# Moving the odd directions' x_proj into the next batch's scans, with new places for stores, table loads and gate banks

### What does this kernel compute?

```python
# block 1, on the group-normed x
xz = in_proj_w @ x                       # 96 -> 2*192
xx, z = split(xz);  z1 = gelu(z)         # z1: the gates
xx = gelu(depthwise_conv3x3(xx) + conv_b)
xs = stack([x_hw, x_wh, x_hw[::-1], x_wh[::-1]])   # x_wh (odd directions): transposed image
x_dbl = einsum('bkdl,kcd->bkcl', xs, x_proj_w)     # per direction: dt, B, C
delta = softplus(dt_w @ dts + dt_b)
h = h * exp(delta * A) + delta * u * B ;  y = sum_n h * C      # scan over L, 16 states
out = out_proj_w @ (layernorm(y_all) * z1)
x = x + out
# block 2, on the group-normed x
q, k, v = split(depthwise_conv3x3(w_qkv @ x))      # q, k normed per head
x = x + w_proj @ softmax(q k^T / sqrt(12)) v
```

### Which lines change?

The odd directions' x_proj of the batch two ahead leaves the end of the back and is done in six stretches of the next scan phase, one chunk in each, in the bank of the state sums at step 16; its copy goes through xd_stage, and the store of the transposed u goes there too. k's three parts are stored at the end of the back, q's at the entry of the next batch. VectorE's, ScalarE's and TensorE's orders in the qkv part are rearranged. ScalarE's Gelu and ln/exp tables are loaded by hand ahead of groups of work, no longer around every chunk. The gates alternate between banks 4/6 and 5/7. The load of input chunk c+2 is issued before the rows and scan inputs of the next batch. The diff, cut:

```diff
-FRONT_SUMS = (6, 9, 12, 15, 17)
-NORM_AT = {(2, 1, 6): 0, (3, 1, 3): 1, (4, 1, 0): 2, (4, 1, 5): 3}
+FRONT_SUMS = (6, 11, 15, 17)
+NORM_AT = {(2, 1, 6): 0, (3, 1, 7): 1, (5, 0, 0): 2, (5, 0, 4): 3}
+ODD_AT, ODD_FIRST = 16, 1
...
+        def odd_chunk(att, more, i):
+            return i - ODD_FIRST if att and more and 0 <= i - ODD_FIRST < CHUNKS else None
... sync: front_chunks
-                    if 3 <= c + 1 < CHUNKS:
-                        load_chunk(fb, c + 1)
                     front_step(fb, c + 1, 20)
                     front_step(fb, c + 1, 23)
+                    if 3 <= c + 2 < CHUNKS:
+                        load_chunk(fb, c + 2)
                     if between is not None:
                         between(c)
-                front_step(fb, CHUNKS + 1, 5)
... sync: stretch
+                    if odd_chunk(ab is not None, more, i) is not None and t == ODD_AT + 3:
+                        store_odd_scan(b + 1, odd_chunk(ab is not None, more, i))
+                    if ab is not None and more and i in (NS - 1, NS) and t == 14:
+                        store_u_odd(b + 1, i - NS + 1)
... sync: enter
-                for o, r in ((0, 0), (1, 0), (0, 1), (1, 1), (0, 2), (1, 2)):
-                    store_part(b - 1, o, r)
+                for r in range(3):
+                    store_part(b - 1, 1, r)
... sync: back
                     front_chunks(fb, between)
-                    for i in range(CHUNKS):
-                        store_odd(fb, i)
...
+                for r in range(3):
+                    store_part(b, 0, r)
... scalar: front_part, after the two Gelus
-                    act.preload_act_table_set(LN_EXP_TABLES)
... scalar: stretch
+                    if scan and odd_chunk(att, more, kk * NS + q) is not None and t == ODD_AT:
+                        project_out(b + 1, CHUNKS + odd_chunk(att, more, kk * NS + q), BANK_Y)
... scalar: gates
-                        act.activation(zg[0][:, piece(c)], bank(5), ACT.Gelu)
-                        act.activation(zg[1][part, cols], ps[part, 7, 0:PC], ACT.Gelu).then_inc(s["z_act"], 1)
+                        act.activation(zg[0][:, piece(c)], bank(4 + c % 2), ACT.Gelu)
+                        act.activation(zg[1][part, cols], ps[part, 6 + c % 2, 0:PC], ACT.Gelu)\
+                            .then_inc(s["z_act"], 1)
... scalar: back, the qkv part (logs is the first half of the old roots)
-                products(0, 6)
-                front(1, "gelu")
-                front(1, "out")
-                squares(0)
-                products(6, 9)
-                squares(1)
-                roots(0)
...
+                tables(GELU_TABLES)
+                products(0, 7)
                 front(1, "gelu")
                 front(1, "out")
                 squares(0)
+                products(7, 12)
                 squares(1)
+                tables(LN_EXP_TABLES)
+                logs(0)
+                tables(GELU_TABLES)
...
                 high_part(1)
-                middle_part(1)
                 front(5, "gelu")
                 front(5, "out")
-                if fb is not None:
-                    for i in range(CHUNKS):
-                        project_out(fb, CHUNKS + i)
+                tables(LN_EXP_TABLES)
+                middle_part(1)
... vector: back
                 scaled(1)
+                first_rest(0)
                 scaled(2)
+                last_part(0)
                 scaled(3)
-                first_rest(0)
-                last_part(0)
                 first_rest(1)
+                last_part(1)
                 (values)
-                if fb is not None:
-                    for sem_o in f_xo:
-                        dve.wait_ge(sem_o, odd_count(fb) + 32)
-                last_part(1)
-                if fb is not None:
-                    dve.wait_ge(s["f_xd"], (fb + 1) * 12)
... tensor: stretch, between the sums
+                    if odd is not None and t == ODD_AT:
+                        sums_copied(t)
+                        odd_projection(b + 1, odd, BANK_Y)
... tensor: gates
-                        if c:
-                            pe.wait_ge(s["z_act"], b * NPC + c)
+                        if c >= 2:
+                            pe.wait_ge(s["z_act"], b * NPC + c - 1)
... tensor: end of back
-                if fb is not None:
-                    for c in range(CHUNKS):
-                        odd_projection(fb, c)
```

More of the change, by code:

```diff
@@ L49 @@
 LN_EXP_TABLES = "natural_log_exp_and_others"
+GELU_TABLES = "gelu_and_others"
 DVE_CHAIN = 44
@@ L342, in unit_sums @@
                     transpose_chunk(fb, AHEAD + FRONT_SUMS.index(n))
+            if fb is not None:
+                transpose_chunk(fb, CHUNKS - 1)
         def job_split(engine, kidx, q, j, name, first):
@@ L395, in even_count @@
         def even_count(fb):
[L397 to L401, removed]
             if isinstance(fb, int) and fb == 0:
                 return 0
-            return fb * 32 - 32
+            return fb * 12 - 6
+        def odd_chunk(att, more, i):
+            return i - ODD_FIRST if att and more and 0 <= i - ODD_FIRST < CHUNKS else None
         def inside_scan(fb):
@@ L605, in front_step @@
                     if f == CHUNKS + 1 and t == 5:
[L606 to L614, removed]
+                        store_u_odd(fb, 0)
+                        store_u_odd(fb, 1)
                     for i in range(3):
@@ L621, in front_step, with store_u_odd, store_odd_scan @@
                               .then_inc(s["f_xds"], 16)
+            def store_u_odd(fb, i):
+                dst = of_batch(u_dram, fb)[0, 1]
+                if i == 0:
+                    sp.wait_ge(s["f_ut"], (fb + 1) * (2 * CHUNKS))
+                    apart(sp)
+                    sp.dma_start(dst[0:DA, :], ut_buf[0][:, :]).then_inc(s["f_uts"], 16)
+                else:
+                    sp.wait_ge(s["f_ut1"], (fb + 1) * CHUNKS)
+                    apart(sp)
+                    for wh in range(2):
+                        sp.dma_start(dst[DA:DI, wh * HL:(wh + 1) * HL], ut_buf[1][64 * wh:64 * wh + 64, :])\
+                          .then_inc(s["f_uts"], 16)
+            def store_odd_scan(fb, c):
+                sp.wait_ge(s["f_xd"], fb * 12 + 6 + c + 1)
+                apart(sp)
+                sp.dma_start(of_batch(xd_dram, fb)[0, 1, :, piece(c)], xd_stage[:, :]).then_inc(s["f_xds"], 16)
             def load_chunk(fb, c):
@@ L654, in front_stored @@
             def front_stored(fb):
-                inside = isinstance(fb, int) and fb == 1
-                sp.wait_ge(s["f_xds"], (even_count(fb) + (12 if inside else 6)) * 16)
+                first = isinstance(fb, int) and fb == 0
+                sp.wait_ge(s["f_xds"], (even_count(fb) + (6 if first else 12)) * 16)
                 apart(sp)
-                if not inside:
+                if first:
                     for sem_o in f_xo:
-                        sp.wait_ge(sem_o, odd_count(fb) + 32)
-                        apart(sp)
+                        sp.wait_ge(sem_o, 32)
                 sp.wait_ge(s["f_uts"], (fb + 1) * 48)
@@ L814, in start @@
                 front_chunks(0)
+                front_step(0, CHUNKS + 1, 5)
                 for c in range(CHUNKS):
@@ L932, in back @@
                     first_scans(b + 1)
+                for r in range(3):
+                    store_part(b, 0, r)
             def attention(ab):
-                for o, r in ((0, 0), (1, 0), (0, 1), (1, 1), (0, 2), (1, 2)):
-                    store_part(ab, o, r)
+                for r in range(3):
+                    store_part(ab, 1, r)
                 parts_stored(ab)
@@ L1223, in first_chunks @@
             def first_chunks(fb, chunks):
+                apart(act)
+                act.preload_act_table_set(GELU_TABLES)
                 front_pads(fb, 0)
@@ L1228, in first_chunks, with project_out @@
                     front_part(fb, c, "out")
-            def project_out(fb, i):
+                apart(act)
+                act.preload_act_table_set(LN_EXP_TABLES)
+            def project_out(fb, i, bk=None):
                 act.wait_ge(s["f_xp"], fb * 12 + i + 1)
                 apart(act)
-                if i >= CHUNKS and not (isinstance(fb, int) and fb == 1):
+                if i >= CHUNKS and isinstance(fb, int) and fb == 0:
                     c = i - CHUNKS
-                    if not (isinstance(fb, int) and fb == 0 and c < 3):
-                        act.wait_ge(f_xo[c % 3], odd_count(fb) + 16 * (c // 3))
-                        apart(act)
+                    if c >= 3:
+                        act.wait_ge(f_xo[c % 3], 16 * (c // 3))
                     act.copy(odd_stage[c % 3], bank(BANK_Y + c % 2)).then_inc(s["f_xd"], 1)
@@ L1242, in project_out @@
                 apart(act)
-                act.copy(xd_stage[:, :], bank(front_bank(fb))).then_inc(s["f_xd"], 1)
+                act.copy(xd_stage[:, :], bank(front_bank(fb) if bk is None else bk)).then_inc(s["f_xd"], 1)
```

(61 more changed lines are left out.)

### Where does the old version spend its time?

The page is one execution under the profiler, slowest core; times in us unless marked ns, Lnnn a source line. Parts: engine busy times, 40 slices in busy tenths (PEclk is TensorE's granted clock), DMA queues, the critical chain, the costliest instruction groups (busy, mean ns, idle before and its releaser), DMA issues.

```text
span 9560.6 us, 176999 instructions
## 1 busy us (share of the span) xinstructions
PE 7792.7 (82%) x54736; PEld 2526.4 (26%) x54736; DVE 7299.7 (76%) x6545; ACT 6386.0 (67%) x11830; POOL 6093.4 (64%) x4450
## 2 busy tenths in 40 slices
PE   5687679898788987888788987889878884988668
PEld 2222222222222232222222222222222221222222
DVE  1899759996699947997499965999579985999610
ACT  2344348785688846886487855888468773888478
POOL 0788628884588826887288844888358882887310
PEclk7555579998899978998799977999789995999789
DMA  2566526663466525665166643666356662665210
GB/s 79 184 199 207 164 79 204 206 208 108 145 206 206 196 67 187 202 208 186 63 200 200 208 132 111 201 211 201 94 164 203 201 191 69 204 209 189 83 29 21
DMA packets 767150, 1534.78 MB, mean 161 GB/s; under 512 B 85304, under 2 KB 411428, under 8 KB 757232
## 3 DMA queue, kind: packets, MB, share of 16 engines
q1 hardware_dynamic: 761584, 1520.71, 49.1%
q10 hardware_dynamic: 4608, 2.36, 0.1%
HBM read 1270.29 MB, written 252.44 MB: 159 GB/s over the span
## 4 chain that ended last, share of the span: by engine, by line
DVE 26%; issue 25%; PE 23%; DMA 11%; POOL 5%; ACT 5%; SPq 4%; DVEq 1%; ACTq 0%; POOLq 0%
DVE ps L1528 8%; DVE job_buf L1549 7%; DVE rings L1549 7%; PE ps L1847 4%; PE ps L1913 3%; PE ps L1977 2%; DMA st_buf<-delta_scratch 2%; POOL hc_buf L1043 2%; ACT probs_buf L1278 2%; PE ps L1901 2%; DMA rings<-delta_scratch 2%; DMA job_u<-u_scratch 2%; PE ps L2119 1%; PE ps L2118 1%; PE ps L2149 1%
## 5 line engine op out<-in xcount | busy, mean ns | idle before, releaser
L1278 ACT ACTIVATE probs_buf<-ps 128x384 f32<-128x384 f32 x6912 | 3072.7, 491 | 747.7 <-PE ps L1977 700.5
L1043 POOL TENSOR_TENSOR hc_buf<-rings,rep 128x768 f32<-128x768 f32 x1152 | 2093.6, 1817 | 1016.8 <-DVE rings L1549 717.2
L1043 POOL TENSOR_TENSOR hc_buf<-job_buf,rep 128x768 f32<-128x768 f32 x1152 | 2094.0, 1818 | 476.7 <-DVE job_buf L1549 431.0
L1977 PE MATMUL ps<-qp_buf,kp_buf 108*128 108x384 bf16 x6912 | 2132.4, 343 | 280.2 <-ACT probs_buf L1278 164.7
L1528 DVE TENSOR_TENSOR ps<-ps,rep 128x768 f32<-128x768 f32 x2304 | 2172.8, 943 | 169.7 <-PE ps L1889 168.5
L1901 PE MATMUL ps<-hc_buf,sum_states 128*32 128x144 f32 x24576 | 1492.3, 327 | 87.5 <-ACT job_buf L1121 40.1
L1913 PE MATMUL ps<-probs_buf,v_buf 128*13 128x384 f32 x13824 | 1530.3, 516 | 28.3 <-ACT probs_buf L1278 20.4
L1888 PE MATMUL ps<-st_buf,pick_channel 96*128 96x512 bf16 x2304 | 981.2, 426 | 564.7 <-DVE rings L1549 262.2
L1549 DVE TENSOR_TENSOR_SCAN job_buf<-rings,ps 128x768 f32<-128x768 f32 x768 | 1369.6, 1783 | 80.4 <-ACT rings L1265 26.5
L1265 ACT ACTIVATE st_buf<-st_buf,a_cols 128x768 f32<-128x768 f32 x1152 | 1075.5, 935 | 260.1 <-DMA st_buf<-delta_scratch 257.6
L1977 PEld LDWEIGHTS ps<-qp_buf,kp_buf 108*128 108x128 bf16 x6912 | 609.7, 97 | 2407.0 <-ACT probs_buf L1278 1745.8
(11 more groups left out here) (196 smaller groups left out, 8104.1 us busy)
## 6 DMA issues: line engine op xcount, KB each, us to landing
st_buf<-delta_scratch SPq DMA_DIRECT2D x1152, 384.0 KB
rings<-delta_scratch SPq DMA_DIRECT2D x1152, 384.0 KB
part_scratch<-job_buf SPq DMA_DIRECT2D x1152, 72.0 KB, 3.5
st_buf<-part_scratch SPq DMA_DIRECT2D x192, 432.0 KB, 7.9
rep<-xd_scratch SPq DMA_DIRECT2D x192, 384.0 KB
job_u<-u_scratch SPq DMA_DIRECT2D x192, 192.0 KB
delta_scratch<-job_buf SPq DMA_DIRECT2D x192, 192.0 KB, 6.6
qp_buf<-qk_scratch SPq DMA_DIRECT2D x864, 36.0 KB
```

The lines of the kernel that those rows point to most:

```text
L1043: pool.tensor_tensor(hc[tile % 2][:, chunk(kk, v)], h_ring[t % 2], rep_third(1, kk, v), ALU.mult).then_inc(s["hc_ready"], 1)
L1278: act.activation(probs[(m % 2) * HG + h], bank(slots["score", p]), ACT.Exp, scale=SCALE)\
L1977: pe.matmul(bank(slots["score", p]), k_parts[:, h, m * 128:(m + 1) * 128], q_ring[:, (kk * NS + q) % 2, h, :], start=True, stop=True).then ...
```

### What were the times without the change?

| | before |
|---|---|
| time, median of 3 | 9570.83 us |
| profiled execution, its own time | 9562.39 us |
| span of the profiled execution | 9560.6 us |
| TensorE busy, weight loads | 7792.7 us (82%), 2526.4 us (26%) |
| VectorE busy | 7299.7 us (76%) |
| ScalarE busy | 6386.0 us (67%) |
| GpSimd busy | 6093.4 us (64%) |
| HBM | 159 GB/s over the span |
| mean granted TensorE clock | 0.84 |

### What was predicted before the run?

It took a chain of short waits across engines, none full, to bound the backs: 48 us saved less 9 charged, net 39 us, times six 234 us; with the first front's 10 us and a deduction, 9571 - 226 = 9345 us, 9265 to 9440.

### Did it help?

The changed kernel takes 9218.08 us, the median of 4 runs (9193.47 to 9229.66), against 9570.66 us before (median of 4). By the medians it is 353 us faster.

A forecast was written before the change was run, and what follows sets the result against it.

The forecast's parts named there:

- the middle of the back: Qkv part of each back: 9.0 us idle at the input chunk saved, another 10 us from norms, ScalarE's order and table loads.
- the scan phases: Six scan phases: TensorE gets six odd projections of about 1.5 us each; with the copy's wait, 9 us per batch charged.
- the gates: Gates in each back: little gain, 4 us at most, as the sum of y ends just before the last gate's table load.
- the end of the back: Back's end: odd x_proj leaves the path, last part of q freed, fewer stores queued before GpSimd; 25 us saved per back.
- the input chunk: In the back, the chunk queued behind the row loads takes 16.48 us; TensorE's 9.0 us idle is counted as saved.
- order and tables: In the back, freed norms, ScalarE's new order and table loads of 1.28 us: another 10 us saved.
- waits that would come up behind those removed: Whole kernel: a little taken off the saving for new waits behind removed ones, making the total saving 226 us.
- The first front: Front of the first batch, at the start: saves some 10 us of table loads.

### Why the direction was right and the gain larger than the range

The main cause of the 353 us is that the backs became 59.7 us shorter each, and the largest single part of it is the odd directions' x_proj, which no longer stands at the end of each back. With it put back there alone, and k's parts stored behind it, the kernel took 9332.31 us beside 9548.66 us of the kernel before; by the ratio, that undoes 125 us. The new order of the qkv part with its table loads is worth 113 us and the earlier load of one input chunk 77 us, each undone by itself; together these two, both in the middle of the back, weigh more than the odd x_proj. All three make 315 us of the 340 us that the ratio gives.

The forecast was 9345 us (9265 to 9440), 226 us saved; the profiled executions differ by 369 us. Of the 143 us that were missed, 41 us lie in the middle of the back, 39 us in the scan phases, 28 us in the last two batches, which have no front, 20 us in the gates and the norm behind them, 9 us in the end of the back and 6 us at the start. Point by point:

- The middle of the back is the first step that failed. The forecast counted TensorE's idle time alone: 9 us for the input chunk and 10 us for order and tables, 19 us a back. The stretch from the first qkv convolution to the last even x_proj gained 25.9 us in the mean of six backs. Idle time gave 15.6 us of that (18.94 to 3.36 us), less than the 19 us. The other 10.3 us had been put at nothing: the same 240 matmuls took 84.90 us in place of 95.19 us, and in the back that was read the granted clock of the stretch rose from 0.85 to 1.00. With only the chunk's load put back late, TensorE waited 7.71 us and the stretch lost 13.2 us. The forecast priced a wait by its own length and left out what the clock does after it. The Trainium skill states the rule ("TensorE: Matmul & The Clock Gate", section "What's actually happening"): the throttled clock is the array's default, and activity releases the throttle. This trace agrees: the stretch with 21.4 us of idle time was granted 0.85, the one with 3.4 us 1.00.
- The scan phases are the second step that failed. Each odd projection was charged 1.5 us of scan time, 9 us a batch and 54 us in all, and 18 us more were taken off for waits that would come up behind those removed: 72 us. The scan phases grew by 5.5 us, 33 us for six, and not where the odd projections stand: the six stretches that hold them take 420.3 us, and took 420.2 us before. With the six projections left out of the scans the kernel was, by the ratio, 17 us faster, 3 us a batch, which its interval does not tell from zero. In one place that was read, TensorE's 1.7 us fell where VectorE has work; VectorE was held for 0.76 us.
- The growth of the scan phase is a wait of the kind that the forecast took off for. GpSimd's first stretch of the scans grew from 74.2 to 79.6 us, and with k's parts stored late it took 73.5 us. VectorE's wait at its third step for GpSimd, which comes late behind k's store, became a wait at its seventh step for the attention's keys, which cannot be loaded before q is stored too.
- The end of the back was put at 25 us for the odd x_proj and the stores together. The stretch from the last even x_proj to GpSimd's first product fell by 26.5 us, from 43.6 to 17.0. That is right in size, but partly by luck, as the parts were not those: the odd x_proj alone is 22 us, and storing k's parts early, which brings the first product 7 us forward, gave 12 us in the whole kernel, which its interval does not tell from zero; the first stretch of the scans, 5.5 us longer, takes most of the 7 us back. In four backs it also held up q's stores by some 4 us: between k's stores and q's, SyncE needs 6.4 to 6.5 us to go back to the head of the loop over the batches, and 2.5 to 2.8 us where k's stores come after that.
- The gates were said to give 4 us at most. The stage that holds them fell by 7.0 us, from 117.1 to 110.1 us; in the back that was read the layer norm now starts where VectorE's sum of y ends, as the forecast reasoned, which is the 4 us. The other 3 us were not isolated. With each of the other parts undone in its turn the stage stayed between 109.0 and 111.3 us, so they did not make it; the gates' banks were never undone.
- The first front was put at 10 us of table loads; GpSimd's first product came 10.8 us sooner, and with the old table loads it came 1.9 us sooner only (263.0 against 264.9 us). That held.
- Nothing was forecast for the last back with a next batch and the end of the kernel, which have no front. They gave 17 and 12 us, less 1.5 us by which the last scan phase grew. With the old order the end, from GpSimd's last product on, took 634.9 us (635.9 before), and with the new one 623.5 us. What gave the 17 us was not isolated.

The table loads themselves: the old ones alone cost 67 us, of which 6.8 us a back and about 9 us at the start, 50 us together, are found in the trace. A load takes 1.28 us: in the run with the old ones, 1.30 us lie between the start of a load at 4505.03 and the start of the Gelu at 4506.33, and in the changed kernel a load starts at 4472.82, 0.02 us after the activation before it ends. The Trainium skill ("ScalarE: Activation LUTs", section "What ACT_TABLE_LOAD costs") gives 1283 ns for the load and some 1380 ns of drain, 2.66 us for a switch. The trace agrees on the load and shows no such drain on ScalarE. The measurement decides here: a load costs its 1.28 us, and only where another engine waits behind it.

### What carries over to other kernels?

A stretch with short waits spread over TensorE's work can be worth more than the waits; here the clock gave 10.3 us on top of 15.6 us of idle time. Look at its granted clock, and price the matmuls left at the full clock if nearly all the waits go. Work at the end of a stage, where the other engines stand still, can be nearly free inside a stage with slack: the odd x_proj was 22 us a back at the end and is some 3 us a batch in the scans, not told from zero. Before a wait is moved up, look at what else the same consumer needs: k's early store bought next to nothing because the next wait needed q, whose stores then came later than q was ready.

### What did the runs show of the hardware that was not expected?

One wait of 7.71 us of TensorE cost 13.2 us in its stretch. After it the same in projection took 3.75 us in place of 2.02 us and the x_proj pair 1.65 us each in place of 0.91 us, at a granted clock of 0.91 over the stretch against 1.00.

SyncE's way back to the head of the loop over the batches took 6.4 to 6.5 us in the changed kernel, right behind three stores of k's parts, and 2.5 to 2.8 us where those stores come after it. GpSimd's took 5.6 to 5.9 us in the changed kernel, and its first product of the scans came only behind that. Why SyncE's two times differ stays open.
